# Reordered stores, deeper rings and chained edge chunks in a two-layer kernel of attention and edge maps

## The edit

In the attention stage, the store of a finished quotient (`spill`) is issued behind the load of x and the store of the tiles of its piece, not ahead of them. The buffers of the inverses and of the quotients (value, high, low) are rings of four instead of two, and the inverses are loaded accordingly further ahead. In the edge stage, the two sums of squares of a quarter stand right behind the first operations of the next quarter, also across a chunk's end (they had closed the chunk); the diagonal map, which waits for the branch matmuls of two quarters before, moves behind the horizontal Sobel map; and the branch matmuls of quarter k always follow those of projection quarter k + 1.

```diff
-        XR, LR, TB, LATE, LT = 2, 4, 4, 4, 2
+        XR, LR, TB, LATE, LT, OR = 2, 4, 4, 4, 2, 4
-        inverse = sb("inverse", [P, 2, CH])          # out_sb, out_lo, out_hi alike
+        inverse = sb("inverse", [P, OR, CH])
...
                 def load_inverse(it, half, j):
-                    sp.wait_ge(divided, START + at(it, half, j) - 1)
+                    if not (isinstance(it, int) and at(it, half, j) < OR):
+                        sp.wait_ge(divided, START + at(it, half, j) - OR + 1)
...
                 def plain(it, conv_of):          # SyncE
                             if j >= LATE:
-                                load_inverse(conv_of, 1, j - LATE + 2)
-                        if conv_of is not None and j >= LATE:
-                            spill(conv_of, 1, j - LATE)
+                                load_inverse(conv_of, 1, j - LATE + OR)
                         if j + XR < NCH:
                             sp.wait_ge(qkv_ready, 3 * (NCH * it + j + 1))
                             load_x(it, j + XR)
                         write_tiles(it, j)
+                        if conv_of is not None and j >= LATE:
+                            spill(conv_of, 1, j - LATE)
...
                 def conv(it, started, last):     # SyncE
-                        if division(it, h + 2, started):
-                            load_inverse(*division(it, h + 2, started))
+                            load_inverse(it, 0, 0)               # at h == 2
+                        if 2 <= h < NCH + 1:
+                            load_inverse(it, 0, h - 1)
...
                     for k in range(KT + 1):      # TensorE, step
                         if pj is not None and k < KT and not (leaving and k == KT - 1):
                             project(*pj, k, fresh)
-                        if mj is not None and k - fresh in range(KT):
+                        if mj is not None and k >= 1:
...
-                            branch(*mj, k - fresh)
+                            branch(*mj, k - 1)
...
                     for k in range(KT):          # ScalarE, step
-                        diagonal(KT * u + k + 1, k % 2)
-                        if k >= 1:
+                        if k >= 1 or prev_m is not None:
                             roots(KT * u + k, (k - 1) % 2)
                         gradients(KT * u + k + 1, k % 2)
+                        diagonal(KT * u + k + 1, k % 2)
                         laplacian(u, k, k % 2)
                         if k == 0 and prev_m is not None:
                             features(*prev_m)
-                    roots(KT * u + KT, (KT - 1) % 2)
...
                 def stencils(b, j, k, follows):  # VectorE
                     side; dx
+                    if follows: sums(n - 1, 1 - s, 0)
                     smooth
+                    if follows: sums(n - 1, 1 - s, 1)
-                    dve.wait_ge(branched, START + n - 2)
-                    diagonal map (maps_of[:, 2]); sobel_h rows
-                    if k >= 1: sums(n - 1, 1 - s, 0)
+                    sobel_h rows
                     sobel_v
-                    if k >= 1: sums(n - 1, 1 - s, 1)
                     sobel_h
+                    dve.wait_ge(branched, START + n - 2)
+                    diagonal map (maps_of[:, 2])
                     vert, cross, laplacian (maps_of[:, 1])
```

More of the change, by code:

```diff
@@ L99, in attention @@
         w_part_hi = ctx.enter_context(nc.sbuf_tensor("w_part_hi", [P, C], F32R))
-        inverse = sb("inverse", [P, 2, CH])
-        with nc.sbuf_tensor("out_sb", [P, 2, CH], F32) as out_sb:
-            pass
-        out_lo = ctx.enter_context(nc.sbuf_tensor("out_lo", [P, 2, CH], F32R))
-        out_hi = ctx.enter_context(nc.sbuf_tensor("out_hi", [P, 2, CH], F32R))
+        inverse = sb("inverse", [P, OR, CH])
+        with nc.sbuf_tensor("out_sb", [P, OR, CH], F32) as out_sb:
+            pass
+        out_lo = ctx.enter_context(nc.sbuf_tensor("out_lo", [P, OR, CH], F32R))
+        out_hi = ctx.enter_context(nc.sbuf_tensor("out_hi", [P, OR, CH], F32R))
         ident = sb("ident", [P, P])
@@ L142, in attention @@
         den_written = sem("inverse_written")
-        inverse_loaded = [sem(f"inverse_loaded{i}") for i in range(2)]
+        inverse_loaded = [sem(f"inverse_loaded{i}") for i in range(OR)]
+        inverse_seen = sem("inverse_seen")
         den_evac = sem("den_evac")
@@ L150, in attention @@
         w_part_split = sem("w_part_split")
-        out_written = [sem(f"out_written{i}") for i in range(2)]
+        out_written = [sem(f"out_written{i}") for i in range(OR)]
         tiles_loaded = [sem(f"tiles_loaded{i}") for i in range(LR)]
@@ L245, in spill @@
                         sp.dma_start(dram["att"][it // HS][it % HS + HS * half][part][:, j * CH:(j + 1) * CH],
-                                     of[:, j % 2, :].bitcast(F32)).then_inc(out_written[j % 2], 16)
+                                     of[:, j % OR, :].bitcast(F32)).then_inc(out_written[j % OR], 16)
                 def write_inverse(it, half):
@@ L252, in load_inverse @@
                 def load_inverse(it, half, j):
-                    sp.wait_ge(divided, START + at(it, half, j) - 1)
-                    sp.dma_start(inverse[:, j % 2, :],
+                    if not (isinstance(it, int) and at(it, half, j) < OR):
+                        sp.wait_ge(divided, START + at(it, half, j) - OR + 1)
+                    sp.dma_start(inverse[:, j % OR, :],
                                  dram["inverse"][half][j * SH:(j + 1) * SH, None, :].to_broadcast([SH, HD, CH])
-                                 ).then_inc(inverse_loaded[j % 2], 16)
+                                 ).then_inc(inverse_loaded[j % OR], 16)
                 def write_w(it, half):
@@ L270, in plain @@
                                 sp.wait_ge(den_written, 16 * START + 32 * conv_of + 32)
-                                for i in range(2):
+                                for i in range(OR):
                                     load_inverse(conv_of, 1, i)
                             if j >= LATE:
-                                load_inverse(conv_of, 1, j - LATE + 2)
-                        if conv_of is not None and j >= LATE:
-                            spill(conv_of, 1, j - LATE)
+                                load_inverse(conv_of, 1, j - LATE + OR)
                         if j + XR < NCH:
@@ L313, in conv @@
                             sp.wait_ge(den_written, 16 * START + 32 * it + 16)
-                        if division(it, h + 2, started):
-                            load_inverse(*division(it, h + 2, started))
+                            sp.sem_inc(inverse_seen, 1)
+                            load_inverse(it, 0, 0)
+                        if 2 <= h < NCH + 1:
+                            load_inverse(it, 0, h - 1)
                         if division(it, h, started):
@@ L335, in first @@
                     load_w_proj(0, 0)
-                    sp.dma_start(out_sb[:, :, :].rearrange("p v c -> p (v c)"), io["bn_rows"]).then_inc(bn_loaded, 16)
+                    sp.dma_start(out_sb[:, 0:2, :].rearrange("p v c -> p (v c)"), io["bn_rows"]).then_inc(bn_loaded, 16)
                     sp.wait_ge(zeroed, 1)
@@ L354, in final @@
                     sp.wait_ge(den_written, 16 * START + 32 * it + 32)
-                    for i in range(2):
+                    for i in range(OR):
                         load_inverse(it, 1, i)
                     for j in range(NCH):
+                        if j + OR < NCH:
+                            load_inverse(it, 1, j + OR)
                         spill(it, 1, j)
-                        if j + 2 < NCH:
-                            load_inverse(it, 1, j + 2)
                     for s in out_written:
-                        sp.wait_ge(s, 16 * START + 16 * at(IT, 0, 0))
+                        sp.wait_ge(s, 16 * START + 32 * at(IT, 0, 0) // OR)
                     sp.wait_ge(w_out_written, 16 * START + 64 * IT)
@@ L553, in round_out @@
                     act.wait_ge(divided, START + at(it, half, j) + 1)
-                    copy(out_hi[:, j % 2, :], out_sb[:, j % 2, :]).then_inc(out_rounded, 1)
+                    copy(out_hi[:, j % OR, :], out_sb[:, j % OR, :]).then_inc(out_rounded, 1)
                 def gather(it, h):
@@ L661, in divide @@
                 def divide(it, half, j):
-                    dve.wait_ge(inverse_loaded[j % 2], 16 * (NCH * it + NCH // 2 * half + j // 2) + 16)
-                    dve.wait_ge(out_written[j % 2], 16 * START + 32 * (NCH * it + NCH // 2 * half + j // 2))
-                    factor = inverse[:, j % 2, :].rearrange("p (y x s) -> p y x s", y=TS, x=TS)
+                    used = NCH // OR * (2 * it + half) + j // OR
+                    dve.wait_ge(inverse_loaded[j % OR], 16 * used + 16)
+                    dve.wait_ge(out_written[j % OR], 16 * START + 32 * used)
+                    factor = inverse[:, j % OR, :].rearrange("p (y x s) -> p y x s", y=TS, x=TS)
```

(27 more changed lines are left out.)

## The computation

```python
# layer 0: linear attention over 4096 positions, heads of 8 channels
qkv = concat([h @ wq.T, h @ wk.T, h @ wv.T])            # (B, 1536, 64, 64)
pw = grouped_1x1(depthwise_5x5(qkv))                    # a second set of heads
f = concat([qkv, pw]).reshape(B, -1, 24, N)
query, key_, value = relu(f[:, :, :8]), relu(f[:, :, 8:16]), f[:, :, 16:]
scores = einsum('bhdn,bhen->bhde', value_with_a_row_of_ones, key_)
out = einsum('bhde,bhen->bhdn', scores, query)
out = out[:, :, :-1] / (out[:, :, -1:] + 1e-15)
x = batch_norm(proj_1x1(out)) + x                       # 1024 -> 512 channels
# layer 1: edge maps, gate, fusion
sobel = sqrt(sobel_h**2 + sobel_v**2 + 1e-8); lap = abs(dw(x, K_LAP))
diag = maximum(abs(dw(x, K_D1)), abs(dw(x, K_D2)));  grad = sqrt(sobel**2 + lap**2 + 1e-8)
feat = gelu(bn(w_branch[k] @ [sobel, lap, diag, grad][k]))    # 4 x 128 channels
att = sigmoid(w2 @ gelu(w1 @ mean(feat)))
out = gelu(channel_norm(w_fuse @ (feat * att) + b)) + x
```

## Where the time went without the edit

| what | measured |
|---|---|
| median of three runs | 5228.77 us |
| profiled execution: its time, its span | 5236.64 us, 5234.8 us |
| TensorE busy over the span | 4784.9 us (91%) |
| VectorE / ScalarE / GpSimd busy | 2861.8 / 2156.9 / 1274.9 us |
| 392 to 588 us (one attention iteration): TensorE, VectorE busy, granted clock | 185.88, 87.39 us, 0.98 |
| 4900 to 4940 us (about one edge chunk): TensorE, VectorE, ScalarE busy, granted clock | 37.66, 35.02, 24.47 us, 1.00 |
| 5000 to 5100 us (chunks without projection, start of the fusion): TensorE, VectorE busy, granted clock | 57.00, 64.32 us, 0.67 |

### Its profile

How to read it: one execution, slowest core, us unless ns; L and a number is a source line. 1 busy time by engine, 2 the same in 40 slices (tenths; PEclk the granted TensorE clock), 3 DMA queues, 4 the chain that set the end, 5 groups by cost and what they waited for, 6 DMA issues and landing times. The chain is left out here.

```text
span 5234.8 us, 69068 instructions
## 1 busy us (share of the span) xinstructions
PE 4784.9 (91%) x23784; PEld 3682.0 (70%) x23784; DVE 2861.8 (55%) x3927; ACT 2156.9 (41%) x3927; POOL 1274.9 (24%) x1030
## 2 busy tenths in 40 slices
PE   8999999999999999999999999589989998998958
PEld 7887887878878878878878788456546645654623
DVE  3444453454454444434544444289678858857865
ACT  3333333333333333333333333046455555545555
POOL 2341432433323314414324333000020030012003
PEclk9999999999999999999999999789999999999969
DMA  6675675675666756756757656767456646745513
GB/s 182 208 252 178 230 258 167 229 235 187 226 227 202 241 185 224 251 173 218 261 172 240 221 194 205 260 192 235 147 169 202 211 142 194 234 141 171 171 37 114
DMA packets 480193, 1044.94 MB, mean 200 GB/s; under 512 B 40368, under 2 KB 90160, under 8 KB 477616
## 3 DMA queue, kind: packets, MB, share of 16 engines
q1 hardware_dynamic: 479920, 1040.98, 60.1%
HBM read 665.02 MB, written 375.82 MB: 199 GB/s over the span
## 5 line engine op out<-in xcount | busy, mean ns | idle before, releaser
L781 POOL TENSOR_TENSOR toeplitz<-taps 128x512 f32<-128x512 f32 x768 | 941.2, 1252 | 936.9 <-PE bank L461 867.2
L461 PEld LDWEIGHTS bank<-toeplitz,columns 128*128 128x128 f32 x8192 | 954.6, 192 | 13.7
L461 PE MATMUL bank<-toeplitz,columns 128*128 128x128 f32 x8192 | 955.8, 275 | 0.0
L376 PE MATMUL bank<-x_hi,w_hi 128*128 128x512 f32 x1536 | 631.0, 411 | 108.8 <-DVE x_lo L631 108.8
L1111 PE MATMUL bank<-edge,w_branch 128*128 128x512 f32 x1024 | 513.0, 649 | 156.7 <-ACT edge L1204 156.7
L378 PE MATMUL bank<-x_lo,w_hi 128*128 128x512 f32 x1536 | 618.1, 402 | 0.0
L377 PE MATMUL bank<-x_hi,w_lo 128*128 128x512 f32 x1536 | 617.3, 402 | 0.0
L1446 POOL TENSOR_TENSOR centred<-centred,x_out 128x512 f32<-128x512 f32 x128 | 164.8, 1321 | 1816.5 <-ACT centred L1253 1816.5
L631 DVE TENSOR_TENSOR x_lo<-x_sb,x_hi 128x1536 fp32r<-128x1536 f32 x128 | 251.3, 1963 | 564.2 <-ACT x_hi L507 564.2
L1097 PE MATMUL bank<-att_hi,w_proj_hi 128*128 128x512 f32 x1024 | 447.3, 437 | 68.1 <-DMA att_lo<-att_dram 56.4
L1111 PEld LDWEIGHTS bank<-edge,w_branch 128*128 128x128 f32 x1024 | 208.9, 208 | 404.1 <-issue 258.9
(11 more groups left out here) (123 smaller groups left out, 6747.1 us busy)
## 6 DMA issues: line engine op xcount, KB each, us to landing
x_sb<-in_x_tiled SPq DMA_DIRECT2D x128, 1024.0 KB, 6.3
tiles_dram<-tiles SPq DMA_DIRECT2D x128, 867.0 KB, 7.6
loaded<-tiles_dram SPq DMA_DIRECT2D x256, 433.5 KB, 5.7
inverse<-inverse_dram SPq DMA_DIRECT2D x256, 256.0 KB, 6.7
att_dram<-out_hi SPq DMA_DIRECT2D x256, 256.0 KB, 3.2
att_dram<-out_lo SPq DMA_DIRECT2D x256, 256.0 KB, 4.4
att_hi<-att_dram SPq DMA_DIRECT2D x64, 1024.0 KB, 7.0
att_lo<-att_dram SPq DMA_DIRECT2D x64, 1024.0 KB, 9.8
```

Of the source, the lines that this page charges most:

```text
L376: nc.tensor.matmul(banks[t][:, :], wh, xh, start=(k == 0), stop=False)
L461: last = nc.tensor.matmul(bank[:, v * M:(v + 1) * M], columns[:, h % 2, t - T_K, v + b, a * HT:(a + TO) * HT], w[:, t, d, :], start=(d == ...
L781: last = nc.gpsimd.tensor_tensor(toeplitz[:, h % 2, t, :].rearrange("p (d o r) -> p d o r", o=HD, r=PL), tap, point, ALU.mult)
```

## On the chip

New time over old: 0.9575, so faster.

The kernel after takes 5004.83 us (median of four runs, 5003.34 to 5006.28), the kernel before, measured beside it, 5228.22 us. The ratio is 0.9575, 95% interval [0.9558, 0.9592]: about 223 us less.

The account below looks back on a forecast made before the run. TensorE, 91% busy, was taken to bound the kernel. Savings of 110 us (attention), 85 (chunk boundaries) and 20 (last three chunks), 215 in all off 5228.8, led to a forecast of 5015 us, range 4955 to 5085.

Parts of the forecast that it names:

- The wait for x and its clock, 110 us: Attention stage: issuing the store behind the load removes about 95 us of TensorE waits plus 30 to 40 of clock; counted 110.
- The rings of four take VectorE's waits away, off the path: Attention stage: rings of four remove VectorE waits that are off the path; no separate gain was given.
- A chunk of 36.6 us after, VectorE nearly the new limit: Edge stage: a chunk falls from 40.0 to 36.6 us, with VectorE, busy 35.0 of 40 us, nearly the new limit.
- 25 boundaries at 3.4 us, 85 us: Edge stage, chunk boundaries: 3.4 us saved on each of 25 boundaries, 85 us in all.
- What closes the boundary: early sums and two projection quarters for the features: Edge stage: early sums give the last maps within about 8 us of VectorE work; features hide in two projection quarters.
- The last three chunks, 20 us: Edge stage, last three chunks without projection: a chain of waits at 0.67 TensorE clock; VectorE needs some 32 a chunk, 20 saved.
- The way to the other side: Edge stage: VectorE without slack delays TensorE every quarter, a chunk takes 44 us, time about 5240; chance of slower 0.02.

## Review

### Why the prediction was right, and which of its steps were not

The time, 5004.8 us, lies 10 us under the 5015 us that I predicted. The attention stage gained 129.1 us where 110 were forecast, the edge stage 102.2 us where 105 were, and this second agreement is in part luck, as said below. The main cause, first part: one in-order queue issues all transfers, and in each sweep two loads of x stood behind a store that waited for VectorE. With the store put behind the load and nothing else changed, the kernel took 5097.05 instead of 5226.03 us, and TensorE's wait for x fell from 108.8 to 15.4 us. Second part: at each chunk's end in the edge stage TensorE waited for ScalarE (features, table load, roots) with only one projection quarter to do meanwhile, and VectorE, held up by a wait for older branch matmuls, could not work ahead. With both orders changed a chunk takes 35.55 instead of up to 39.9 us, and the edge stage 1803.2 instead of 1905.4 us.

Step by step:

- **The wait for x and its clock, 110 us.** The mechanism was right, the size too small: 129.1 us in the profiles. The wait gave back 93.3 us, as forecast (95). TensorE's busy time in this stage, for the same matmuls, fell by 32.4 us (3089.60 to 3057.23), which is the clock: it stood at its lower level for 64.9 us less. I had found 30 to 40 us for that too and then counted 110, a discount that no row supported; the undisturbed sum of the two terms was the better number. In the sweep, the first matmul after a wait of 3.94 us took 0.80 us, where 0.39 is usual and 0.47 was measured without a wait.
- **The rings of four take VectorE's waits away, off the path.** Right: with the rings alone the kernel took 5234.95 us, ratio 1.0014 [1.0, 1.0027].
- **A chunk of 36.6 us after, VectorE nearly the new limit.** Wrong by 1.05 us: it is 35.55 us, four quarters at TensorE's own pace, with VectorE busy 34.04 of it. VectorE, 96% busy, was close to being a limit and was not one.
- **25 boundaries at 3.4 us, 85 us.** The sum came out near by luck (102.2 less 23.9 for the last three chunks leaves 78.3 us). I had read one boundary, whose chunk was 4.4 us too long, and taken it for all. In an image of before, the chunk starts at 4369.48, 4409.41, 4449.31, 4487.50, 4524.29, 4561.11 and 4597.90 are 39.9, 39.9, 38.2 and three times 36.8 us apart: the wait is 2.34 us at the end of the first three and 0.95 us at the others, and only the first two hold a slow group (5.42 and 5.40 us) as well. That is 15.1 us over six chunks of 35.55, 2.5 us each and not 4.4. The chunk after had been put too long by 1.05 us, which offset a part of this. Such chunks give 57 us in the whole stage, and the other 22 us came from where I had not looked, around the ends of the images. There a wait of 5.6 us at an image's first boundary is gone, and a new one of 2.88 us stands in its eighth chunk (0.49 before).
- **What closes the boundary: early sums and two projection quarters for the features.** Half right. The two projection quarters are worth 39 us: with the old order on TensorE the kernel took 5044.28 us. The prediction did not name the late diagonal map, which is worth more: with that map early again the kernel took 5057.54 us, 53 us more. Its wait for the branch of two quarters before had stood ahead of most of VectorE's work of a quarter and held up work that needed no such wait: VectorE stood there for 125.6 us before, 32.2 us after, and 79.9 us with the map early again. The sums that are chained over a chunk's end do nothing: with them back at the chunk's end the kernel took 5001.48 us. The early place of the sums inside a chunk was not tried alone; with ScalarE's order it has about 15 us to share, what is left of VectorE's and ScalarE's 67 us beside the diagonal map's 53.
- **The parts do not add.** TensorE's order alone, without VectorE's, gave 25 us (5072.03 against 5097.05 us), VectorE's without TensorE's gave 53 us (5044.28 against 5097.05), both together 92 us (5004.83). The edge stage by itself took 1902.8 us with the store moved alone, 1875.9 and 1843.7 us with one of the two orders, and 1803.2 us with both. With one of them alone the wait moves: to before the last branch (0.49 us) or to before the first (1.83 us).
- **The last three chunks, 20 us.** Right: 112.5 to 88.6 us, 23.9 us. It comes from VectorE's and ScalarE's order: with TensorE's old order and theirs new it is 89.3 us, with theirs old and TensorE's new 110.4 us. VectorE's busy time there is the same, 80.39 and 80.52 us; its share rose from 71% to 91%.
- **The way to the other side (VectorE short of time in every quarter, each wait halving the clock).** It did not happen: in the first three images no branch matmul waited from the second chunk to the seventh, and in the last image none from the second to the fifth. Nor does each wait cost clock: after 1.83 us in the run with TensorE's old order the group took 3.70 us, and after 2.34 us in the kernel before it took 5.40 us in some chunks and 3.70 in others.

On the clock, the Trainium skill (TensorE: Matmul & The Clock Gate, "HAM oscillation — how this bites in real kernels") says that a kernel whose TensorE waits again and again, long enough for its clock to drop, pays for a slow start each time. By that section the price of a repeated wait is more than its length; the traces agree where the group behind it takes 5.40 instead of 3.43 us, and do not at the starts with 3.70 us.

### What to carry to other kernels

In an in-order queue, look at what a transfer on the path stands behind: a store that waits for another engine belongs behind it. Here moving it gave 129 us, and rings of four instead of two gave nothing. The same holds for an engine: put the one operation that waits for an old consumer last in its group, and everything that needs no wait ahead of it. Before multiplying the price of one boundary by their number, read several of them, as their waits may differ by a factor of two or more within one image.

### What the runs showed of the hardware that was not expected

- VectorE kept 96% busy (34.04 of 35.55 us) in a chunk, while over the stage it stood 49 times for branch matmuls at the diagonal map (32.2 us in all), and TensorE did not wait in that chunk.
- The same wait of 2.34 us was followed by a group of 5.40 us at some chunk starts (4409.41) and of 3.70 us at others (4449.31, 4487.50) of the same image, and so in each of the four images at the same chunks. The granted clock from 4409.3 to 4415 us is 0.70, from 4449.2 to 4455 us 1.00. Nor does the length of the wait decide by itself: 2.88 us in an eighth chunk of the kernel after were followed by 3.70 us, and 2.80 us in the run with TensorE's old order by 5.40 us. What decides it was not tried.
- Before the four features ScalarE loads a table (1.28 us). Where TensorE waited 2.34 us in the kernel before, this load started only after the last branch matmul (12 boundaries); where it waited 0.95 us, the load had run ahead of it (9 boundaries). What lets it run ahead was not tried.
- The attention stage of one and the same code scattered by 12 us between executions (3188.3 to 3200.3), the edge stage, where compared, by less than 3. In the execution of 3188.3 us the clock stood at its lower level for 109.2 us of the attention stage, in that of 3200.3 us for 133.1 us, and 23.9 us more at half speed make up the 12.
